# 21 products of the identity with itself in three waits of TensorE, ahead of its loop

## What was changed

`keep_busy(7)` is called in three places of TensorE's straight code: after the cross attention's scores, after its weighted values, and after the two products that open the score banks. Each call issues seven float32 products of the 128x128 identity with itself, into the first 128 columns of the bank `pm1`; nobody reads what they write. Nothing else is changed. Every later instruction of TensorE, its loop included, stands further on in its program.

```diff
         @block.tensor
         def _(pe):
+            def keep_busy(n):
+
+
+                for _ in range(n):
+                    pe.matmul(M[1][:, 0:P], ident[:, :], ident[:, :], start=True, stop=True)
+
             pe.wait_ge(const_in, 16)
...
             last.then_inc(xsc, 1)
+            keep_busy(7)
             pe.wait_ge(xp, 1)
...
+            keep_busy(7)
             turn_y0(0)
             pe.wait_ge(const_set, 3)
 
             for q in range(2):
                 pe.matmul(S[q][:, :], identb[:, :], maskb[:, 0, :, :], start=True, stop=True, skip_group_check=True)\
                     .then_inc(opened, 1)
+
+            keep_busy(7)
 
             def step(at):
```

## The computation

```python
x = x + jnp.tanh(g_xattn[0]) * _L0_xattn_ref(_layernorm(x), ctx_1024, Wq, bq, Wk, bk, Wv, bv)
x = x + jnp.tanh(g_ffn[0]) * _L0_ffn_ref(_layernorm(x), Wqkv, ..., W2, b2)

def _L0_ffn_ref(x, ...):
    for i in range(6):
        x = attn_layer(shift_tokens(x), Wqkv[i], q_scale[i], k_scale[i], Wo[i]) + x
        x = ffn_layer(shift_tokens(x), ln_g[i], ln_b[i], W1[i], b1[i], W2[i], b2[i]) + x
    return x
```

## Baseline

| | |
|---|---|
| time, median of 3 runs | 1704.98 us (1697.83 to 1709.0) |
| the profiled execution's own time | 1703.84 us |
| its span in the trace | 1702.0 us |
| mean granted TensorE clock | 0.97 |

### Its profile

How to read it: one execution, slowest core, us unless ns; L and a number is a source line. 1 busy time by engine, 2 the same in 40 slices (tenths; PEclk the granted TensorE clock), 3 DMA queues, 4 the chain that set the end, 5 groups by cost and what they waited for, 6 DMA issues and landing times.

```text
span 1702.0 us, 53727 instructions
## 1 busy us (share of the span) xinstructions
PE 1555.9 (91%) x19782; PEld 888.0 (52%) x19782; DVE 1440.7 (85%) x2555; ACT 1223.5 (72%) x1887; POOL 1138.8 (67%) x938
## 2 busy tenths in 40 slices
PE   4689999999999999999999999999999999999986
PEld 3245555555554555555555554555555555555553
DVE  5799999898898888978989888889889898898852
ACT  2487877877777777767777777787777777776840
POOL 6687776776766666756766776677666667676720
PEclk7899999999999999999999999999999999999998
DMA  4023332333423233323233332223342323332331
GB/s 144 9 47 74 72 60 48 58 61 64 87 53 58 43 57 70 81 53 61 44 57 68 71 79 48 50 53 59 62 89 51 58 43 57 70 78 44 60 66 28
DMA packets 230881, 103.56 MB, mean 61 GB/s; under 512 B 164606, under 2 KB 203644, under 8 KB 230652
## 3 DMA queue, kind: packets, MB, share of 16 engines
q1 hardware_dynamic: 230652, 100.03, 29.8%
HBM read 19.23 MB, written 2.10 MB: 13 GB/s over the span
## 4 chain that ended last, share of the span: by engine, by line
PE 49%; DVE 14%; issue 12%; ACT 4%; POOL 2%; DVEq 1%; SPq 0%; ACTq 0%; DMA 0%; POOLq 0%
PE px L641 13%; PE ps L676 7%; PE px L655 6%; PE po L701 5%; PE px L661 5%; PE pm L749 4%; PE pm L758 3%; PE pm L766 3%; PE pm L724 3%; DVE t L967 2%; DVE t L952 2%; DVE ss L937 1%; PE po L695 1%; DVE ssum L973 1%; ACT ps L516 1%
## 5 line engine op out<-in xcount | busy, mean ns | idle before, releaser
L1138 POOL TENSOR_TENSOR t<-t 128x1024 f32<-128x1024 f32 x192 | 452.6, 2363 | 114.7 <-DVE t L967 114.1
L1145 POOL TENSOR_TENSOR qkr<-t,rn 128x1024 f32<-128x1024 f32 x192 | 361.3, 1903 | 135.8 <-PE px L655 131.0
L641 PE MATMUL px<-wqkv,xstage 128*128 (+1 forms) x768 | 392.1, 628 | 16.8 <-DVE t L967 10.3
L952 DVE TENSOR_TENSOR t<-px,tab 128x512 f32<-128x512 f32 x384 | 262.5, 684 | 72.1 <-ACT sq L497 60.1
L497 ACT ACTIVATE sq<-px 128x512 f32<-128x512 f32 x384 | 226.6, 597 | 129.8 <-PE px L641 127.3
L967 DVE TENSOR_TENSOR t<-px,tab 128x512 f32<-128x512 f32 x384 | 261.1, 680 | 0.7
L937 DVE TENSOR_REDUCE ss<-sq 128x16 f32<-128x1024 f32 x192 | 231.3, 1206 | 0.0
L655 PE MATMUL px<-ident,qkr 128*128 128x128 f32 x1536 | 220.6, 281 | 11.7 <-DVE t L967 10.3
L641 PEld LDWEIGHTS px<-wqkv,xstage 128*128 128x128 f32 x768 | 125.2, 190 | 200.4 <-issue 124.9
L701 PE MATMUL po<-pT,vb 128*64 128x128 f32 x3072 | 209.5, 290 | 5.2 <-DMA pT<-pown 4.3
L701 PEld LDWEIGHTS po<-pT,vb 128*64 128x64 f32 x3072 | 185.1, 145 | 51.8 <-issue 40.7
(11 more groups left out here) (124 smaller groups left out, 2133.0 us busy)
## 6 DMA issues: line engine op xcount, KB each, us to landing
pT<-pown SPq DMA_DIRECT2D x384, 64.0 KB
pT<-pbef SPq DMA_DIRECT2D x288, 64.0 KB
pE<-pbef SPq DMA_DIRECT2D x72, 256.0 KB, 4.0
wqkv<-in_L_ffn_Wqkv_dram SPq DMA_DIRECT2D x36, 256.0 KB, 3.9
vE<-vb SPq DMA_DIRECT2D x72, 128.0 KB, 2.6
xstage<-xst SPq DMA_DIRECT2D x96, 64.0 KB, 1.9
wo<-in_L_ffn_Wo_dram SPq DMA_DIRECT2D x6, 512.0 KB
out_dram<-wqkv SPq DMA_DIRECT2D x8, 256.0 KB, 2.3
```

What stands on the lines that cost most here:

```text
L641: pe.matmul(X[c % 2][:, :], xstage[:, p.u, :], w, start=True, stop=True).then_inc(qk_done, 1)
L952: dve.tensor_tensor(t1[:, r.u % 2, cs].rearrange("p (h d) -> p h d", d=DH), src, tb[:, c // 2, :].unsqueeze(1).to_broadcast([P, HP, DH]), ...
L1138: pool.tensor_tensor(t1[:, n.u % 2, ks], t1[:, n.u % 2, ks], t2[:, ks], ALU.add)\
L1145: pool.tensor_tensor(qkr[:, k * INNER:(k + 1) * INNER].rearrange("p (a d) -> p a d", d=DH), t1[:, n.u % 2, k * INNER:(k + 1) * INNER].rear ...
```

## Timing with the edit

Run time went down by 4.3%.

The changed kernel takes 1631.55 us (median of 4 runs, 1630.03 to 1635.43) against 1706.99 us (median of 4). The ratio is 0.9569, with a 95% interval of 0.9525 to 0.9612: 4.3% faster, outside the forecast range.

What follows compares the result with a forecast made beforehand. TensorE was taken to bound the loop. The products would save 4 us once; some 4 us of stops in each of 19 turns might shift either way, no change likeliest. Forecast: 1701 us, range 1670 to 1733 us.

Steps and rivals of the forecast that it cites:

- Where TensorE bounds the kernel: In the loop: the chain of waits gives TensorE 49% of the span and another 12% to "issue".
- three stops: At each loop turn: issue wait, stopped score and half clock after the first stop, together some 4 us in 19 turns each.
- the wait of its first product: At each turn of the loop the first matmul waits 2.2 us for "issue", 35.6 us in 16 turns.
- the stop in a score: In the loop, one score per turn stops for up to 1.1 us.
- the half clock behind the head: After the first stop of a loop turn the clock is at half for some 3 us, worth 1.6 us more.
- What the move does to these stops: In the loop: 84 added instructions shift the stops by one amount every turn, direction unknown; no change likeliest, within 1% 0.50.
- The most favourable case that was priced: In the loop: the clock not falling and the score not stopping gives about 1660 us; faster by over 1% had chance 0.28.
- The products: Ahead of the loop: three groups of seven fit the waits; if they hold the clock up, 4 us saved, once.
- The strongest way to slower: Loop head stops twice: 2.2 us more in 19 turns, 42 us, so 1743 us; slower by over 1% had chance 0.22.

## Review

### Why the prediction was wrong

**The main cause.** Before the change TensorE fetched the instructions of its loop again in every turn; after it, only in the first. With the loop moved by 84 instructions that do no work, and no product, the kernel took 1634 us, as fast as with the products (1632 us); with the products kept and the loop moved by a whole packet of 256 instructions it took 1714 us, as slow as before (1707 to 1710 us). Packets of instructions fell from nine a turn to none, and a turn from 67.2 to 63.2 us; 18 turns make 72.0 of the 71.7 us by which the spans differ.

**Where TensorE bounds the kernel: right, with one term too large.** The loop held the time, and three stops were named beforehand as some 4 us in each of 19 turns: the wait of its first product (2.2 us a turn), the stop in a score (0.65 us a turn, 10.3 us in 16) and the half clock behind the head (1.6 us). What went was 4.0 us a turn. The 1.6 us came from one head, though, where the weighting behind it took 3.63 us. Over the 18 heads that waited it took 1.97 to 3.68 us, 2.71 on average, against 1.97 us at every one after the change: 0.7 us a turn. The three then make some 3.6 us, and the remaining 0.4 is not accounted for; that the sum came out right is in part luck.

**What the move does to these stops: the step that failed.** The prediction said that the added instructions "shift where these stops fall by one amount in every turn" and that the rows don't tell which way, so it took no change as likeliest and set the low end at 1670 us. The stops are not shifted, they are gone: 72.0 us in 18 turns. The prediction took the stops in every turn as given, and asked only where they fall. But the wait at the head, the half clock and the stop in the score have one cause, and it is either there in a turn or not: a kernel with 44 waits that are already met added to the body had turns of 63.6 us without a packet, and, where the head's instructions had to be fetched, a wait of 4.1 us and behind it a turn of 69.2 us at a clock of 0.93.

**What the trace before could have told.** The page before shows 202 packets, 3.31 MB, in the instruction queue, and its trace nine of them in one turn far into the loop, 726 to 794 us. That says that TensorE does not keep the loop's instructions from turn to turn. Whether it could keep them, with the loop at another place, that trace leaves open, so a chance for a gain of 70 us belonged in the forecast. The most favourable case that was priced, about 1660 us, took off the half clock and the stop in a score and left the wait at the head standing, and it lay outside the stated range all the same. With that wait gone too, the prediction's own 4 us in 19 turns are 76 us, which gives 1625 us.

**The products: mis-sized, and little either way.** 4 us were counted for a higher clock in the cross attention and the first projection. The clock there rose from 0.51 to 0.70 (20 to 43 us), and the first projection fell from 3.78 to 1.98 us, yet the loop began only 1.6 us earlier (322.9 us against 324.5 us), because the projection still began with the arrival of its input (43.25 against 43.30 us).

**The strongest way to slower** was a head that stops twice, 4.4 us in place of 2.2. No run of the change showed it. With 64 met waits added to the body, and its head at the same place, the kernel took 1799 us (one run) and the head waited 4.8 us a turn, but in one longer stop: its packet was asked for 0.6 to 0.9 us behind the end of the turn's last product, and 0.8 to 1.2 us ahead of it before the change. So a loss of that size was possible, by another way.

**How the place decides, and what stays open.** The body is 1745 instructions, 6.8 packets of 256. Before the change nine packets come in a turn, which fits a body that lies over eight packets and one fetched ahead behind the loop's end: the trace has that one at 721.6 us and the head's own, which took 2.02 us, at 722.3 us. In the eight traces of this case the loop goes back 144 times, 18 in each. At 67 of these returns the head waited, and each time two such packets came just ahead of it; at the other 77 there was one or none, and no such wait. That the packet ahead pushes the head's out fits this, and is not tested by itself. In the body with 64 added waits, 1809 instructions and so more than seven packets, nothing was fetched again in the last turn, so eight can stay; the nine did not. The Trainium skill, "Runtime: NRT & Kernel Launch", section "Instruction fetch mechanics", gives TensorE an instruction memory of 128 KiB, refilled in blocks of 16 KiB, which makes eight blocks, an estimate from these two figures; the packets of 16.4 KB here and the nine that don't stay agree. The exact edge is not settled. The first form of the theory, that only a body within seven packets is kept (48 good places of 256), fell: moved by 131 instructions the kernel took 1626 us (one run) with no packet in the loop after its first turn. And near the edge it is a matter of single turns: moved by 151, 11 turns were fetched anew (1681 us); with 44 waits in the body, three (1657 us).

### What to carry to other kernels

Look for instruction packets inside a turn of a loop: those that come turn after turn are its own code fetched again, nine a turn here. Where a loop's first instruction waits for "issue" in every turn, try its place, with a few met waits ahead of it, before working on its content, and count the packets per turn, which tell more than one time. And any edit ahead of such a loop, or in it, can move it over the edge: 20 instructions more ahead of the loop cost 3% here (1681 against 1626 us), which would be put down to whatever the edit was meant to do.

### What the runs showed of the hardware

The same code in the same execution, with 44 met waits in the body, ran 63.6 us a turn when it was kept and up to 69.2 us when it was fetched. A wait of 2.6 us at the head was followed by some 3 us at or near 0.50 of the clock (1.2 in place of 2.4 GHz), so the wait was paid for again in part: the weighting there took 1.7 us longer. Not every wait cost that: at two of the 18 heads that waited before the change the weighting took the full-clock 1.97 us. The Trainium skill, "Runtime: NRT & Kernel Launch", section "Instruction fetch mechanics", also says that the instruction memory is only two cache lines and that a taken branch outside the current two pages forces a fetch of its target; for TensorE the measurement differs, since after the change 18 branches back over 1744 instructions, nearly seven packets, went without a packet and without a wait.
